# Adding the squares of two feature tiles on GpSimd before the FFN's norm statistics (8 cores, attention + FFN block)

## The chip, the cores and the metric

The kernel runs on all 8 cores of one Trainium2 chip. Each core handles two of the sixteen sequences and shares nothing with the others. The metric is the device time in microseconds of the slowest core. Engines are named as in the profile: PE is TensorE, ACT is ScalarE, DVE is VectorE, POOL is GpSimd, SP is the engine that issues DMAs.

## The reference

Input X is 16 sequences x 2048 positions x 1024 features, f32. One attention layer (softmax over the query axis, causal mask), a residual and a layer norm come first; then an FFN of three blocks, a residual and a last layer norm. The part that the change touches is the first half of each FFN block:

```python
for blk in range(3):
    i0, i1 = (2 * blk, 2 * blk + 1)
    y = _qlora_linear(h, qweights[i0], scales[i0], biases[i0], lora_a[i0], lora_b[i0])
    y = _layernorm(y, ln_gamma[blk], ln_beta[blk])
    y = jax.nn.gelu(y, approximate=False)
    y = _qlora_linear(y, qweights[i1], scales[i1], biases[i1], lora_a[i1], lora_b[i1])
    h = y + h
```

with `_layernorm` = (x - mean) / sqrt(var + 1e-5) * gamma + beta over the 1024 features. The weights are dequantised from 4-bit integers, with the LoRA product added.

## The kernel before, in words

The kernel writes one list of instructions for each engine (class `Queue`) in the order of the Python program, with semaphore waits. Each engine runs its list in order. All SBUF data lies in one large tensor, POOLT, so the profile shows that name for nearly everything; PSUM is eight banks of 128x512 f32, `ps0` to `ps7`, taken and given back through `bank_take` and `bank_give`.

First the attention runs for both sequences, with the dequantisation of the FFN weights between its matmuls. From about 600 us of the trace the FFN runs: for sequence g = 0, 1 and block n = 0, 1, 2 (lines 1161 to 1198) a y1 stage of four tiles and then a y2 stage (n < 2) or a y3 stage (n = 2) of four tiles. A tile t is 512 positions by all 1024 features, kept with features on the partitions as eight feature tiles of 128x512.

`y1(t, n)` (line 960) does the first linear layer of a block. The weights have been centred over the features, so the output has mean zero and the norm needs only the sum of squares. For each feature tile o it does this, one "group":

- `pre` (line 944) may take one scale step from a queue: DVE multiplies a feature tile of an earlier tile by 1/sqrt(var) (`step`, line 986, a bf16 by an f32 operand, both in SBUF). It does so for three of four groups.
- eight matmuls accumulate the feature tile in a bank (line 1001).
- ACT evicts it with the bias into FY as bf16 (line 1005).
- DVE squares it into one of five bf16 buffers FSQ (line 1010).
- `post` (line 955) issues ACT's Gelu of the scaled tile.
- `after_groups(3, ...)` (lines 195 and 1012) sets a due time three groups on for the statistic matmul `stat_mm` (line 966): ones (each 1/1024) times the square, so that the mean of the squares accumulates in one bank over the eight feature tiles, on all partitions. It is thus issued after the second group behind its own. FSQ is free again when it is done.

After the eighth statistic matmul, which is issued after the second group (o = 1) of the next tile, `finish` (line 976) puts Ln and Exp on ACT, giving 1/sqrt(var + eps). ACT loads an activation table before Ln and again before the next Gelu. One group later the eight scale steps join the queue. So the first tile of a stage has no scale steps beside it, the second gets its first ones in its fourth group, and later tiles have a backlog.

`split_res(t)` (line 1061) queues eight more DVE subtractions per tile in block n = 2, for the next tiles' groups. `y2` (line 1026) adds the second linear layer to the residual; in block n = 1 GpSimd adds the first residual (line 1052). `y3` (line 1068) computes the last layer with the positions on the partitions and the final norm. GpSimd issues the output DMAs (line 1143), and in the attention stage multiplies the dequantised weights (lines 441 and 443) and scales the attention output (line 729). At the start of the second sequence ACT casts the input tiles to bf16 (`cast_piece`, line 819).

SBUF: F_SQ (line 51) has room for five buffers of 256 words. A_MU (line 37) holds the mean rows MR of the attention. `p_att` is the attention's last matmul.

Of the kernel before, what the change touches and what calls it, by code (L numbers as in the profile page):

```python
# [12 lines left out]
ALU = mybir.AluOpType  # L13
# [5 lines left out]
EC = 8  # L19
# [17 lines left out]
A_MU = 49408  # L37
# [89 lines left out]
def build_program():  # L127
# [19 lines left out]
    with ExitStack() as ctx:  # L147
# [6 lines left out]
        ps = [ctx.enter_context(nc.psum_tensor(f"ps{i}", [128, 512], F32))  # L154
              for i in range(8)]
# [7 lines left out]
        b16v = lambda a, n: plb[:, 2 * a:2 * a + n]  # L163
        i32v = lambda a, n: pli[:, a:a + n]
        col = lambda c: sm[:, c:c + 1]
        ones_b, eye_b, mask_b = cb[:, 0:128], cb[:, 128:256], cb[:, 256:384]
# [5 lines left out]
        def newsem():  # L172
            semn[0] += 1
            return ctx.enter_context(nc.semaphore(f"s{semn[0]}"))

        pe, dve, act, pool, sp = (Queue(newsem()) for _ in range(5))
# [5 lines left out]
        def bank_take():  # L182
            return free.pop(0)

        def bank_give(b, *toks):
            free.append((b, toks))
# [8 lines left out]
        def after_groups(n, fn):  # L195
            due.append((groups[0] + n, fn))
            due.sort(key=lambda d: d[0])
# [5 lines left out]
        def group_end(u):  # L203
            groups[0] += 1
            units[0] += u
            run_due()
            if pieces and (groups[0] % 2 == 0 or len(pieces) > 4):
                pieces.pop(0)()
            while slots_bg and slots_bg[0][0] <= units[0]:
                slots_bg.pop(0)[1]()  # L210
# [5 lines left out]
        def mm(out, lhsT, rhs, start, stop, *after, sig=False):  # L216
            return pe.put(lambda e: e.matmul(out, lhsT, rhs, start=start, stop=stop),  # L217
                          *after, sig=sig)

        def a_act(out, in_, func, *after, bias=0.0, scale=1.0, acc=None):  # L220
            return act.put(lambda e: e.activation(out, in_, func, bias=bias, scale=scale,  # L221
                                                  accum_out=acc), *after)

        def v_tt(out, a, b, op, *after):
            return dve.put(lambda e: e.tensor_tensor(out, a, b, op), *after)  # L225
# [97 lines left out]
        b, fr = bank_take()  # L323
# [17 lines left out]
        for h in range(2):  # L341
            bk = [bank_take() for _ in range(EC)]
            for o in range(EC):
                for et in range(EC):
                    p = mm(ps[bk[et][0]][:], WK[o][:, et * 128:(et + 1) * 128],
                           WQ[o][:, h * 512:(h + 1) * 512], o == 0, o == EC - 1,
                           k_wk[o], k_wq[h][o], *(bk[et][1] if o == 0 else ()),
                           sig=o == EC - 1)
# [446 lines left out]
        FW = [[b16v(F_W[s] + c * 512, 1024) for c in range(EC)] for s in range(2)]  # L795
        FRS = [f32v(a, 512) for a in F_RS]
        FSQ = [b16v(F_SQ + s * 256, 512) for s in range(5)]
        FXR = [f32v(F_XR + s * 512, 512) for s in range(4)]
        FOUT = [f32v(a, 1024) for a in F_OUT]
        s_fh = [slot() for _ in range(4)]  # L800
# [125 lines left out]
        p_att = last_pv[0]  # L926
# [5 lines left out]
        fy_free[1] = (rg_free[0], p_att)  # L932
        fy_free[2], fy_free[3] = (p_att,), (p_att,)
        frs_free = [(p_att,)] * 4
        fsq_free = [p_att] * 5
        act_att = (act.sem, act.n)
        cnt = {"sq": 0, "rs": 0, "xr": 0, "out": 0, "fo": 0}
        finals = []
# [5 lines left out]
        def pre(rate, res_rate):  # L944

            credit[0] = min(credit[0] + rate, 1.75)
            if gel_q and credit[0] >= 1.0:
                credit[0] -= 1.0
                gel_now.append(gel_q.pop(0)())
            credit[1] = min(credit[1] + res_rate, 1.75)  # L950
            if res_q and credit[1] >= 1.0:
                credit[1] -= 1.0
                res_q.pop(0)()

        def post():

            while gel_now:
                gel_now.pop(0)()

        def y1(t, n):  # L960
            w = 2 * n
            s = w % 2
            sb = [None]
            k_g[t] = [None] * EC

            def stat_mm(o, q, tok):
                if o == 0:
                    sb[0], fr = bank_take()
                else:
                    fr = ()  # L970
                p = mm(ps[sb[0]][:], ones_b, FSQ[q], o == 0, o == EC - 1, tok, *fr, sig=True)
                fsq_free[q] = p
                if o == EC - 1:
                    finish(p)

            def finish(p):
                i = cnt["rs"] % 4
                cnt["rs"] += 1
                assert frs_free[i] is not None
                tl = a_act(FRS[i], ps[sb[0]][:], AF.Ln, p, *frs_free[i], bias=col(S_EPS))  # L980
                bank_give(sb[0], tl)
                te = a_act(FRS[i], FRS[i], AF.Exp, tl, scale=-0.5)
                frs_free[i] = None

                def step(o):
                    tm = v_tt(FY[t][o], FY[t][o], FRS[i], ALU.mult, te)
                    if o == EC - 1:
                        frs_free[i] = (tm,)

                    def gelu():  # L990
                        k_g[t][o] = a_act(FY[t][o], FY[t][o], AF.Gelu, tm, bias=bet(n, o),
                                          scale=gam(n, o))
                    return gelu
                after_groups(1, lambda: gel_q.extend(
                    [lambda o=o: step(o) for o in range(EC)]))

            for o in range(EC):
                pre(0.75, 1.0)
                b, fr = bank_take()
                for c in range(EC):  # L1000
                    p = mm(ps[b][:], FW[s][c][:, o * 128:(o + 1) * 128], FHB[t][c],
                           c == 0, c == EC - 1, k_fw[w][c], k_hb[t][c],
                           *(fr if c == 0 else ()), sig=c == EC - 1)
                late = sq_free if (cnt["sq"] == 4) else ()
                ty = a_act(FY[t][o], ps[b][:], AF.Identity, p, k_fb,
                           *(fy_free[t] if o == 0 else ()), *late, bias=fbc(w, o))
                bank_give(b, ty)
                q = cnt["sq"] % 5
                cnt["sq"] += 1
                tq = v_tt(FSQ[q], FY[t][o], FY[t][o], ALU.mult, ty, fsq_free[q])  # L1010
                post()
                after_groups(3, lambda o=o, q=q, tq=tq: stat_mm(o, q, tq))
                group_end(8)
            fw_free[s] = (p,)
            fhb_free[t] = (p,)
# [10 lines left out]
        def y2(t, n, g):  # L1026
# [4 lines left out]
            for o in range(EC):  # L1031
# [15 lines left out]
                if n == 1:  # L1047
                    q = cnt["xr"] % 4
                    cnt["xr"] += 1
                    kx = sp.dma(s_xr[q], FXR[q], x1s[g, t, :, o * 512:(o + 1) * 512],  # L1050
                                *xr_free[q])
                    tr = pool.put(lambda e, h=h, q=q: e.tensor_tensor(h, h, FXR[q], ALU.add),  # L1052
                                  kx, hb[o], th)
# [107 lines left out]
        for g in range(NSEQ):  # L1161
            for n in range(NBLK):
                k_res = {t: [None] * EC for t in range(4)} if n == 1 else (k_res if n else {})
                k_lo = {t: [None] * EC for t in range(4)}
                for t in range(4):
                    if g == 0 and n == 0:
                        if t == 0:
                            load_h(0, 2)
                            load_h(0, 3)
                        if t in (1, 2):  # L1170
                            for i in range(2):
                                after_groups(1 + 2 * i, lambda t=t, i=i: cast_h(t + 1, i))
                    y1(t, n)
                    if n == 0 and g == 0 and t == 1:

                        while pieces:
                            pieces.pop(0)()
                        xr_free = [(rg_free[1],)] * 4
                        fout_free = [(rg_free[2],), (rg_free[2],), (rg_free[3],), (rg_free[3],)]
                    if n == 2:  # L1180
                        split_res(t)
# [88 lines left out]
```

How the kernel before makes its waits and increments, by code:

```python
    def emit(self, e, last):  # L108
        for todo, fn, sem, by in self.items:
            for s, v in todo:
                e.wait_ge(s, v)
            inst = fn(e)
            if sem is not None:
                inst.then_inc(sem, by)
        for s, v in last:
            e.wait_ge(s, v)
```

## Time and profile before

| | us |
|---|---|
| three runs, slowest core | 1354.38, 1379.65, 1473.52 |
| median of the three | 1379.65 |
| span of the profiled execution, slowest core (core 1) | 1347.5 |
| spans of the eight cores | 1335.3 to 1347.5 |

| engine | busy us | share of the span |
|---|---|---|
| PE | 1300.4 | 97% |
| ACT | 709.7 | 53% |
| DVE | 699.3 | 52% |
| POOL | 383.4 | 28% |

The span goes from the first to the last instruction. The profiled execution's own time is not listed beside it; the lowest of the runs is 6.9 us above its span. A busy time counts the time in which the engine has an instruction in work. Matmuls are pipelined: one of 512 columns is listed with about 380 ns, while the next starts some 216 ns after it, so start times tell more than lengths. In the timelines a row that ends in "x8" is eight instructions of one kind in a row; its second number is the time from the first start to the last end.

### The profile page before, as it was taken

What the parts mean: (1) busy time and instruction counts of PE and PEld (TensorE: products, weight loads), DVE (VectorE), ACT (ScalarE), POOL (GpSimd) and SP (SyncE); (2) the same over time, 40 slices, a digit from 0 to 9 for tenths busy, and PEclk for the clock granted to TensorE, in tenths of its full rate; (3) what the DMA queues carried; (4) which work ended last, traced back from release to release, by engine and by line L of the source; (5) the groups of instructions that cost most, each with busy time, mean ns of one, the idle gap of its engine ahead of it and who ended that gap; (6) DMA issues with size and microseconds to landing.
All of it is one profiled execution on the core that took longest, in us unless ns stands there. A gap on an engine that the chain in (4) does not pass through costs nothing.

```text
span 1347.5 us, 21063 instructions; the slowest of 8 cores (1335.3 to 1347.5 us)
## 1 busy us (share of the span) xinstructions
PE 1300.4 (97%) x6740; PEld 607.0 (45%) x6740; DVE 699.3 (52%) x1429; ACT 709.7 (53%) x1072; POOL 383.4 (28%) x304
## 2 busy tenths in 40 slices
PE   5999999998989999999999999999999999999998
PEld 2444444443434544444444444445544444444454
DVE  2235556542254456445553484577535524745774
ACT  2233126652202265536864884676678648846853
POOL 0132544665853356330000057001100000570010
PEclk9998999998999899999999999999999999999999
DMA  8967546898956345693101056016731010560023
GB/s 253 187 195 230 178 148 157 245 273 247 293 169 209 128 157 187 218 326 153 63 0 63 1 177 199 1 63 203 250 111 63 1 63 1 167 190 19 1 104 147
DMA packets 71370, 196.80 MB, mean 146 GB/s; under 512 B 6032, under 2 KB 14816, under 8 KB 68192
## 3 DMA queue, kind: packets, MB, share of 16 engines
q1 hardware_dynamic: 51520, 141.66, 33.5%
q0 software_dynamic: 19456, 53.62, 13.5%
q8 instruction: 57, 0.93, 0.3%
q14 instruction: 49, 0.40, 0.1%
q10 hardware_dynamic: 288, 0.19, 0.1%
HBM read 158.85 MB, written 46.15 MB: 152 GB/s over the span
## 4 chain that ended last, share of the span: by engine, by line
PE 79%; DMA 7%; DVE 3%; ACT 3%; issue 3%; POOL 2%; SPq 1%; DVEq 0%; ACTq 0%; POOLq 0%
PE ps L217 79%; ACT POOLT L221 3%; DMA weffs<-POOLT 2%; DMA POOLT<-sc_t 2%; DVE POOLT L225 1%; DMA POOLT<-wq 1%; POOL POOLT L729 1%; DMA POOLT<-lb_h 1%; DVE SM L1094 1%; SPq L105 1%; DMA POOLT<-x1s 1%; POOL POOLT L443 1%; DVE SM L234 0%; POOL POOLT L441 0%; ACT L221 0%
## 5 line engine op out<-in xcount | busy, mean ns | idle before, releaser
L217 PE MATMUL ps<-POOLT 128*128 128x512 bf16 (+3 forms) x5600 | 1231.9, 375 | 16.0 <-ACT POOLT L268 5.5
L217 PEld LDWEIGHTS ps<-POOLT 128*128 128x128 bf16 (+1 forms) x5600 | 532.0, 98 | 649.6 <-issue 73.6
L221 ACT ACTIVATE POOLT<-ps,SM 128x512 bf16<-128x512 f32 (+4 forms) x396 | 263.2, 682 | 278.5 <-PE ps L217 181.9
L225 DVE TENSOR_TENSOR POOLT<-POOLT 128x512 bf16<-128x512 bf16 (+2 forms) x456 | 251.9, 590 | 201.3 <-ACT POOLT L221 178.5
L225 DVE TENSOR_TENSOR POOLT<-ps,POOLT 128x512 bf16<-128x512 f32 (+1 forms) x186 | 123.4, 687 | 152.7 <-PE ps L217 111.3
L1052 POOL TENSOR_TENSOR POOLT<-POOLT 128x512 f32<-128x512 f32 x64 | 89.8, 1424 | 353.7 <-DMA POOLT<-x1s 346.1
L221 ACT ACTIVATE POOLT<-POOLT 128x512 bf16<-128x512 f32 (+3 forms) x186 | 125.7, 686 | 120.9 <-DVE POOLT L225 67.4
L221 ACT ACTIVATE POOLT<-POOLT,SM 128x512 bf16<-128x512 f32 (+2 forms) x120 | 109.7, 917 | 132.8 <-DVE SM L228 92.6
L221 ACT ACTIVATE POOLT<-POOLT,CF 128x512 bf16<-128x512 bf16 x192 | 154.9, 808 | 44.3 <-DVE POOLT L225 43.2
L234 DVE SCALAR_TENSOR_TENSOR POOLT<-ps,SM,POOLT 128x512 f32<-128x512 f32 x128 | 96.0, 750 | 81.0 <-PE ps L217 80.4
L443 POOL TENSOR_TENSOR POOLT<-POOLT 128x1024 f32<-128x1024 f32 x48 | 113.0, 2355 | 28.0 <-DMA POOLT<-sc_t 23.7
L217 PE MATMUL ps<-POOLT,CB 128*128 128x512 bf16 (+2 forms) x336 | 98.3, 381 | 15.8 <-ACT POOLT L221 7.6
L441 POOL TENSOR_SCALAR POOLT<-POOLT 128x1024 f32<-128x1024 int32 x48 | 50.2, 1045 | 166.0 <-DMA POOLT<-qw_t 165.7
L105 POOL DMA_DIRECT2D out<-POOLT x28 | 15.0, 535 | 246.0 <-ACT POOLT L221 246.0
L729 POOL TENSOR_TENSOR POOLT<-POOLT 128x1024 f32<-128x1024 f32 x28 | 65.9, 2360 | 33.0 <-ACT POOLT L221 32.8
L633 DVE TENSOR_REDUCE SM<-ps 128x1 f32<-128x512 f32 (+3 forms) x80 | 48.7, 611 | 37.7 <-PE ps L217 37.0
L221 ACT ACT_TABLE_LOAD x49 | 62.9, 1283 | 10.2 <-DVE POOLT L225 3.9
L1094 DVE BATCH_NORM_STATS2 SM<-ps 128x6 f32<-128x512 f32 x64 | 43.7, 693 | 20.7 <-PE ps L217 19.3
L228 DVE TENSOR_SCALAR POOLT<-ps,SM 128x512 bf16<-128x512 f32 (+1 forms) x36 | 26.9, 755 | 47.9 <-PE ps L217 47.4
L217 PEld LDWEIGHTS ps<-POOLT,CB 128*128 128x128 bf16 (+2 forms) x336 | 25.3, 95 | 55.4 <-issue 35.0
L217 PEld LDWEIGHTS ps<-CB,POOLT 128*128 128x128 bf16 x512 | 34.0, 98 | 15.1
L105 POOL DMA_DIRECT2D weffs<-POOLT x48 | 28.3, 590 | 40.8 <-ACT POOLT L221 26.2
(56 smaller groups left out, 280.6 us busy)
## 6 DMA issues: line engine op xcount, KB each, us to landing
POOLT<-qw_t SPq DMA_DIRECT2D x48, 512.0 KB, 5.1
POOLT<-sc_t SPq DMA_DIRECT2D x48, 512.0 KB, 6.5
POOLT<-weffs SPq DMA_DIRECT2D x24, 1024.0 KB, 7.7
POOLT<-xt SPq DMA_DIRECT2D x16, 1024.0 KB, 10.7
x1s<-POOLT POOLq DMA_DIRECT2D x16, 1024.0 KB, 8.2
POOLT<-x1s SPq DMA_DIRECT2D x8, 2048.0 KB, 12.3
POOLT<-x1s SPq DMA_DIRECT2D x64, 256.0 KB, 3.4
out<-POOLT POOLq DMA_DIRECT2D x28, 512.0 KB, 4.5
```

What stands on the lines that cost most here:

```text
L105: self.items.append((todo, lambda e: e.dma_start(out=out, in_=in_), slot.sem, 16))
L217: return pe.put(lambda e: e.matmul(out, lhsT, rhs, start=start, stop=stop), *after, sig=sig)
L221: return act.put(lambda e: e.activation(out, in_, func, bias=bias, scale=scale, accum_out=acc), *after)
L225: return dve.put(lambda e: e.tensor_tensor(out, a, b, op), *after)
L228: return dve.put(lambda e: e.tensor_scalar(out, a, s1, s2, op0, op1), *after)
L234: return dve.put(lambda e: e.scalar_tensor_tensor(out, a, s, b, op0, op1, accum_out=acc, reverse1=rev), *after)
L441: t = pool.put(lambda e: e.tensor_scalar(q, i32v(a, 1024), 1.0 / 7.5, -1.0, ALU.mult, ALU.add), dq_ld[s][0])
L443: dq_ab[s] = pool.put(lambda e: e.tensor_tensor(q, q, f32v(a + 1024, 1024), ALU.mult), t, dq_ld[s][1])
L633: t = dve.put(lambda e, b=b, lo=lo, n=n: e.tensor_reduce(col(ro + n), ps[b][:, lo:512], AX.X, ALU.max, negate=True), p)
L729: ta = pool.put(lambda e: e.tensor_tensor(r3, r3, rr, ALU.mult), t, *k_r)
L1052: tr = pool.put(lambda e, h=h, q=q: e.tensor_tensor(h, h, FXR[q], ALU.add), kx, hb[o], th)
L1094: tb.append(dve.put(lambda e, b=b, k2=k2, fo=fo: e.bn_stats(sm[:, fo + 6 * k2:fo + 6 * k2 + 6], ps[b][:]), p, *fin_free[i]))
```

## The change

The square buffers become seven; the two new ones lie over A_MU. In `y1` every second feature tile (o = 1, 3, 5, 7) issues on GpSimd an in-place bf16 add of its square buffer into that of the feature tile before, and the statistic matmul is issued for the pair, with the due time counted from the second of the two. The second buffer of a pair is free after the add, the first after the matmul. The accumulation starts at o = 1.

```diff
@@ line 797
         FSQ = [b16v(F_SQ + s * 256, 512) for s in range(5)]
+        FSQ += [b16v(A_MU + s * 256, 512) for s in range(2)]
@@ line 935
-        fsq_free = [p_att] * 5
+        fsq_free = [p_att] * 7
@@ line 963, y1
             sb = [None]
             k_g[t] = [None] * EC
 
+            pair = []
+
             def stat_mm(o, q, tok):
-                if o == 0:
+                if o == 1:
                     sb[0], fr = bank_take()
                 else:
                     fr = ()
-                p = mm(ps[sb[0]][:], ones_b, FSQ[q], o == 0, o == EC - 1, tok, *fr, sig=True)
+                p = mm(ps[sb[0]][:], ones_b, FSQ[q], o == 1, o == EC - 1, tok, *fr, sig=True)
                 fsq_free[q] = p
@@ line 1004, y1
                 late = sq_free if (cnt["sq"] == 4) else ()
+                first = o % 2 == 0
                 ty = a_act(FY[t][o], ps[b][:], AF.Identity, p, k_fb,
                            *(fy_free[t] if o == 0 else ()), *late, bias=fbc(w, o))
                 bank_give(b, ty)
-                q = cnt["sq"] % 5
+                q = cnt["sq"] % 7
                 cnt["sq"] += 1
                 tq = v_tt(FSQ[q], FY[t][o], FY[t][o], ALU.mult, ty, fsq_free[q])
                 post()
-                after_groups(3, lambda o=o, q=q, tq=tq: stat_mm(o, q, tq))
+                if first:
+                    pair[:] = [q, tq]
+                else:
+                    q0, tq0 = pair
+                    tp = pool.put(lambda e, a=FSQ[q0], b=FSQ[q]: e.tensor_tensor(a, a, b, ALU.add),
+                                  tq0, tq)
+                    fsq_free[q] = tp
+                    after_groups(3, lambda o=o, q0=q0, tp=tp: stat_mm(o, q0, tp))
                 group_end(8)
```

## Rows read from the trace of the kernel before

**Rows 1.** Page, part 1 (busy us, share, instructions) and part 4 (chain, by engine)

```profile
PE 1300.4 (97%) x6740; PEld 607.0 (45%) x6740; DVE 699.3 (52%) x1429; ACT 709.7 (53%) x1072; POOL 383.4 (28%) x304
...
PE 79%; DMA 7%; DVE 3%; ACT 3%; issue 3%; POOL 2%; SPq 1%; DVEq 0%; ACTq 0%; POOLq 0%
```

**Rows 2.** Spans and granted clocks of the cores, the slowest one

```profile
core 1: 1347.5 us, clock 0.988
```

**Rows 3.** Busy by stretch: stages y1 n=1, n=2, g=0; engines, PEclk, DMA, GB/s

```profile
717.00:779.00 62.00, 61.08 (x283) 27.53 (x282) 22.54 (x47) 44.15 (x61) 0.00 (x0) 1.00 0.10 35
...
836.00:898.00 62.00, 61.09 (x284) 27.55 (x282) 36.56 (x71) 44.16 (x61) 1.27 (x1) 1.00 0.10 35
```

**Rows 4.** Groups by form: matmuls with a matrix of CB (busy, mean ns, idle before)

```profile
L217 PE MATMUL ps<-POOLT,CB 128*128 128x512 bf16 x208 | 77.3, 379 | 6.4 <-DVE POOLT L225 6.4
```

**Rows 5.** Timeline of PE, fourth y1 tile of g=0, n=1 (start us, us, ...)

```profile
766.15 0.38 PE L217 MATMUL ps<-POOLT,CB 128*128 128x512 bf16 x1
...
772.20 1.89 PE L217 MATMUL ps<-POOLT 128*128 128x512 bf16 x8
774.54 0.38 PE L217 MATMUL ps<-POOLT,CB 128*128 128x512 bf16 x1 [0.46 <-DVE POOLT L225]
...
782.31 0.38 PE L217 MATMUL ps<-POOLT,CB 128*128 128x512 bf16 x1
```

**Rows 6.** Timeline of PE, second tile of the same stage

```profile
734.46 0.38 PE L217 MATMUL ps<-POOLT,CB 128*128 128x512 bf16 x1
...
750.00 0.38 PE L217 MATMUL ps<-POOLT,CB 128*128 128x512 bf16 x1
```

**Rows 7.** GpSimd's lines 1052 and 441: duration ns min/median/max, first and last start

```profile
L1052 POOL TENSOR_TENSOR POOLT<-POOLT x64: 1258/1271/1767, 788.6 to 1208.7; 128x512 f32<-128x512 f32 x64
...
L441 POOL TENSOR_SCALAR POOLT<-POOLT x48: 1034/1040/1107, 83.2 to 534.8; 128x1024 f32<-128x1024 int32 x48
```

**Rows 8.** Chain in order of time, 720 to 790 us (start us, us, what)

```profile
773.97 0.43 DVE POOLT L225
774.41 0.14 issue
```

**Rows 9.** Timelines of DVE and POOL, start of y2, n=1

```profile
788.65 1.77 DVE L225 TENSOR_TENSOR POOLT<-POOLT 128x512 bf16<-128x512 bf16 x1
...
788.61 1.26 POOL L1052 TENSOR_TENSOR POOLT<-POOLT 128x512 f32<-128x512 f32 x1 [161.86 <-DMA POOLT<-x1s]
...
789.84 1.72 POOL L1052 TENSOR_TENSOR POOLT<-POOLT 128x512 f32<-128x512 f32 x1
```

**Rows 10.** Timelines of DVE and POOL, first squares of y1, n=2

```profile
837.11 0.81 DVE L225 TENSOR_TENSOR POOLT<-POOLT 128x512 bf16<-128x512 bf16 x1 [1.76 <-ACT POOLT L221]
...
836.37 1.27 POOL L1052 TENSOR_TENSOR POOLT<-POOLT 128x512 f32<-128x512 f32 x1 [0.46 <-ACT POOLT L221]
```

**Rows 11.** Timeline of ACT, the fourth tile of rows 5

```profile
766.41 0.69 ACT L221 ACTIVATE POOLT<-ps,SM 128x512 bf16<-128x512 f32 x1 [0.55 <-PE ps L217]
...
767.82 1.28 ACT L221 ACT_TABLE_LOAD   x1
...
770.43 0.67 ACT L221 ACTIVATE POOLT<-ps,SM 128x512 bf16<-128x512 f32 x1
...
773.13 1.25 ACT L221 ACTIVATE POOLT<-ps,SM 128x512 bf16<-128x512 f32 x2
```

**Rows 12.** Timeline of DVE, the scale step behind that tile's fourth square

```profile
774.32 0.68 DVE L225 TENSOR_TENSOR POOLT<-POOLT 128x512 bf16<-128x512 bf16 x1
```

**Rows 13.** Timeline of DVE, the second tile of rows 6

```profile
739.82 1.02 DVE L225 TENSOR_TENSOR POOLT<-POOLT 128x512 bf16<-128x512 bf16 x2
...
744.11 0.43 DVE L225 TENSOR_TENSOR POOLT<-POOLT 128x512 bf16<-128x512 bf16 x1 [0.25 <-ACT POOLT L221]
```

**Rows 14.** Timeline of DVE, fourth y1 tile of n=2, g=0

```profile
892.62 7.38 DVE L225 TENSOR_TENSOR POOLT<-POOLT 128x512 bf16<-128x512 bf16 x14 [1.67 <-ACT POOLT L221]
```

**Rows 15.** Timeline of PE, first y1 tile of g=1, n=0

```profile
982.33 0.38 PE L217 MATMUL ps<-POOLT,CB 128*128 128x512 bf16 x1 [0.54 <-DVE POOLT L225]
```

## The prediction

> **What bounds the kernel now.** I read the page first: TensorE (PE) is busy for 97% of the span and makes up 79% of the chain that ended last, while GpSimd (POOL) is at 28% [rows 1]. Next the cores: the slowest has 1347.5 us at a mean granted clock of 0.988, so the clock gives nothing to explain [rows 2]. Then the busy times by stage. The change touches only the y1 stages of the FFN (six of them: three blocks by two sequences, four tiles each, eight groups of eight matmuls a tile). In both stages shown PE is busy 61 of 62 us, ACT about 44 and VectorE (DVE) 22.5 in a plain block but 36.6 in the last block of a sequence, whose residual subtractions (split_res) run there; GpSimd does next to nothing [rows 3]. PE sets the pace here, so matmuls taken away count in full, unless something new makes PE wait.
>
> The statistic matmuls are in the group of 208 with the ones matrix (192 of them, 16 from the attention), and that group shows PE idle for 6.4 us in all, waiting for a DVE result [rows 4]. So the path to the statistic is tight already in places. The timeline of PE says where: in the fourth tile of a y1 stage a group starts at 772.20, its statistic matmul would follow 1.73 us later, at 773.93, and starts only at 774.54, 0.61 late; the next group starts 0.22 after it [rows 5]. From the statistic matmul at 766.15 to the one a tile later, at 782.31, are 16.16 us, where the undisturbed tile has 15.54 (734.46 to 750.00), which is eight times 1.942 [rows 5, 6]. Such a wait comes in the third and the fourth tile of each stage: 12 tiles.
>
> **What is removed.** 96 of 192 statistic matmuls go. By the start-to-start times one costs 0.22 us, so an undisturbed tile falls from 15.54 to 14.68: 8 x 1.73 + 4 x 0.22, a saving of 0.86. Over 24 tiles that is 20.7 us, if nothing waits.
>
> **What is added.** A two-input add on GpSimd for each pair, 96 in all. No row has a bf16 add there. The nearest is the f32 add of the same 128x512 size: 1.27 us median. A one-input GpSimd operation on 1024 elements takes 1.04, so about 0.5 to 0.6 for 512, is the lower bound; 1.77, the longest of the same add, the upper [rows 7]. I take 1.27, since that row has the same count of inputs and elements; a gain below 0.5 I exclude, since two inputs are read instead of one.
>
> Its hand-over costs also count: between the end of a DVE operation and the matmul that waits for it the chain shows 0.14, from 774.41 [rows 8]. So from the end of the second square to the matmul it was 0.14 and becomes 0.14 + 1.27 + 0.14. The matmul comes three groups after the second square's group as before, but those groups now carry fewer statistic matmuls, so it is due sooner as well: the distance shrinks while the path grows.
>
> **The port.** Squares and the scale steps before Gelu (line 986) each read two SBUF operands. While GpSimd added from 788.61 to 789.87, a DVE scale step that started at 788.65 took 1.77 and ended 0.55 after the add; the next add then took 1.72 instead of 1.27 [rows 9]; alone such a step takes 0.68 [rows 12]. A lone square beside an add took 0.81 where 0.43 is usual [rows 8] (it ended at 837.92, 0.28 after the add's end at 837.64) [rows 10]. So these operations exclude one another: an add makes DVE stand still, and waits for the DVE operation that is in work. In rows 9 the two take turns. The Trainium skill ("SBUF — State Buffer", section "Who interferes with whom") says the same: a DVE instruction with two SBUF inputs and a GpSimd instruction that reads SBUF exclude each other for the whole instruction, the one that issued first keeping the ports. The trace agrees, by those 1.77 us; the rule also leaves open whether DVE operations that follow each other without a gap let GpSimd in, which is a rival below. The skill's "GPSIMD Engine Reference", section "Engine selection", speaks against the change: it sends elementwise adds to VectorE, as GpSimd is about twice as slow for two inputs. Here the f32 add's 1.27 against 0.68 for a DVE one agrees.
>
> **One tile by the clock.** I call S the start of the last statistic matmul of the previous tile; it is issued after the second group of the current one. Take the fourth tile, S = 766.15. ACT evicts group 1 at 766.41, does a Gelu, loads a table (767.82), does Ln and Exp, evicts group 2 (770.43), loads a table again, does a Gelu, and evicts group 3 at 773.13, that is S + 6.98, though its matmuls were long done; all this hangs on S and not on the speed of PE, so it does not get shorter [rows 11]. The square of group 3 then runs from 773.97 for 0.43, to S + 8.25 [rows 8]. The next DVE operation is a scale step that follows at once and ends about 0.60 later [rows 12]. The add waits for it: it runs from S + 8.85 to 10.12 and the matmul starts at S + 10.26. It is due at S + 0.22 + 4 x 1.73 + 0.22 = S + 7.34. PE loses 2.92 where it lost 0.61. The next pairs: the square of group 4 is held to 10.12 by the add, a scale step, the square of group 5 and another scale step follow, the second add runs from about 12.2 to 13.45, and its matmul at 13.6 is before its due time, 10.26 + 0.22 + 3.45 = 13.93. The third, from 16.07 to 17.34, gives 17.48 against 17.59. So the tile takes 14.68 + 2.92 = 17.6 us instead of 16.16: **1.44 more**, for all that its four matmuls are gone.
>
> The second tile has no Gelu ahead of its Ln. Its group-3 square ends at 740.25 (739.82 and 0.43), S + 5.8, the scale step behind it at about S + 6.44, so the add ends at 7.71 and the matmul starts at 7.85, 0.51 late; group 5's square starts at 744.11, S + 9.65, ends at 10.08, the scale step at 10.7, the matmul is at 12.1 against 11.5 [rows 13]. 14.68 + 0.51 + 0.6 = 15.8 against 15.54: **0.24 more**. The first tile has no scale steps: from the end of its square to the matmul there is 1.55 and it is in time, so it **saves 0.86**.
>
> A plain stage thus costs -0.86 + 0.24 + 2 x 1.44 = +2.3; four of them +9.
>
> **The last blocks.** In the third block eight subtractions of about 0.6 a tile join DVE's queue, ahead of the squares: in the fourth tile DVE ran 14 operations without a gap for 7.38 us from 892.62 [rows 14]. Its load, 8 x 0.43 + 6 x 0.6 + 8 x 0.6 = 11.8, fits into 16; with four adds of 1.27 that shut it out it is 17 us, more than the tile had. By the same schedule the second pair's matmul starts at S + 14.8 (0.86 late), the third's at 18.7 (0.27 late), so tiles three and four take 18.7 against 16.16, 2.6 more; the second takes by the same sums about 17.4 against 15.54, 1.9 more. With the first tile's -0.86 the stage costs 6.2; two of them 12.5. In the second sequence's first tile ACT has four casts queued and PE waited already at 982.33 [rows 15]; I count its saving of 0.86 as lost and one more us: +1.9.
>
> **The sum.** 9 + 12.5 + 1.9 = 23.4 us slower. What is moved costs nothing: the two new buffers lie on the mean rows of the attention (A_MU), and wait for p_att like the other five, which is over by then; the bank is taken a group later, and no row shows PE waiting for a bank of this stage. The second square of a pair gives its buffer back at the add, and seven buffers are seven groups, 12 us. GpSimd's own queue in y1 holds only a few DMA issues, so the adds queue behind nothing.
>
> The span is 1347.5; the lowest of the runs is 1354.4, and I take 6.9 as what lies around the span. The sum is made on 1354.4: 1354.4 + 23.4 = **1377.8 us**, say 1378, or 1.7% slower. The median of the three runs, 1379.65, is 25 above the execution that I can read; a median like that would stand as much above my number.
>
> **Rivals.**
> (a) *PE keeps its pace.* Were the statistic never late, the kernel would save 20.7 us: 1334. For it: PE bounds the stage, GpSimd is free. Against: the 0.61 of rows 5 exists before anything is added. Chance 0.05.
> (b) *The add is light.* If a bf16 add takes 0.7, the fourth tile's matmul starts at S + 9.7: 2.35 late, tile 17.0, +0.87; the second tile -0.35; a plain stage +0.5, a last one about +2.6, in all 7 with no loss in the cast tile: 1362. For it: half the bytes. Against: the cost per element of the two-input row is twice that of the one-input row. Chance 0.22.
> (c) *GpSimd is let in only when DVE has a gap.* Then the add of the fourth tile waits for the whole run of four DVE operations, to S + 9.8, its matmul starts at 11.2, 3.85 late, and a tile costs 2.4 more instead of 1.44; in the last blocks the run does not end before about S + 12.7, the matmul starts at 14.1, 6.8 late, 6.5 more a tile, 4 in the second. Sum: 4 x (-0.86 + 0.5 + 2 x 2.4) + 2 x (-0.86 + 4 + 2 x 6.5) = 18 + 32 = 50: 1404, slower. For it: the gapless runs of rows 14. Against: rows 9, where they alternate. Chance 0.23.
> (d) *The other side of no change*, faster by a little: the add gets in before the scale step (0.6 sooner) and is also light. The fourth tile's matmul is then 1.9 late, +0.4; the second saves 0.8; a plain stage -0.8, a last one about 0: 1351. It decides once square-to-matmul is under about 1.1 us instead of the 2.15 that I have. Chance 0.06.
> The forecast itself has 0.44; its own range is 1365 to 1390.
>
> **How the numbers follow.** The range reaches from (d) to (c): 1350 to 1406. A measurement of this kernel can tell about 2% from no change, 27 us. Faster by more than that needs more than all 20.7: 0.02. Slower by it: all of (c) and about a quarter of the forecast, 0.23 + 0.12 = 0.35. The rest, 0.63, is within.
>
> **What would show it.** 96 fewer matmuls in the group of 208; 96 adds of 128x512 bf16 on GpSimd near 1.3 us; PE's idle time before the statistic matmuls up from 6 to some 40 us, put down to POOL; DVE operations of y1 that take over 1 us; the longest waits in the third and fourth tile of a stage, 2 to 3 us each, at the second pair. I am wrong if the adds take under 0.8 us, if PE's idle time in y1 stays under 10 us, or if the wait stands at every pair.

## The result, and the profile after

The changed kernel takes **1378.09 us** (median of four executions, 1373.41 to 1378.75). The kernel before takes 1367.02 us in the median of its four executions beside these, two of which were disturbed and are left out of the comparison. The ratio after to before is **1.0198, 95% interval 1.0168 to 1.0228**. That is 2%, or about 27 us slower on 1351. The profiled execution took 1378.75 us, with a span of 1377.2 on its slowest core, core 2, against 1347.5 on core 1.

The page of the changed kernel, its parts 1 and 4 (they answer to [rows 1]):

```profile
PE 1292.3 (94%) x6644; PEld 599.1 (43%) x6644; DVE 726.8 (53%) x1429; ACT 710.9 (52%) x1072; POOL 518.5 (38%) x400
...
PE 71%; ACT 7%; DMA 6%; issue 5%; DVE 5%; POOL 5%; SPq 1%; DVEq 0%; ACTq 0%; POOLq 0%
```

The 96 matmuls are gone and the 96 adds are there. PE has lost 8 points of the chain, and they went to ACT, DVE, POOL and issue: a path through the other engines now sets the pace in places. The groups by form, changed kernel (line 1020 is the add; they answer to [rows 4] and [rows 7]):

```profile
L1020 POOL TENSOR_TENSOR POOLT<-POOLT 128x512 bf16<-128x512 bf16 x96 | 135.3, 1409 | 391.9 <-DVE POOLT L225 391.9
...
L217 PE MATMUL ps<-POOLT,CB 128*128 128x512 bf16 x112 | 41.0, 378 | 44.3 <-POOL POOLT L1020 43.9
```

PE stood 6.4 us before statistic matmuls; now it stands 44.3 us, and 43.9 of them wait for the add. The timeline of PE in the fourth y1 tile of g=0, n=1 (the tile of [rows 5]), with the start of the tile before it:

```profile
754.86 0.38 PE L217 MATMUL ps<-POOLT,CB 128*128 128x512 bf16 x1
...
764.86 0.38 PE L217 MATMUL ps<-POOLT,CB 128*128 128x512 bf16 x1 [2.50 <-POOL POOLT L1020]
765.07 5.30 PE L217 MATMUL ps<-POOLT 128*128 128x512 bf16 x16
...
770.21 0.38 PE L217 MATMUL ps<-POOLT,CB 128*128 128x512 bf16 x1
...
773.88 0.38 PE L217 MATMUL ps<-POOLT,CB 128*128 128x512 bf16 x1
...
783.88 0.38 PE L217 MATMUL ps<-POOLT,CB 128*128 128x512 bf16 x1 [2.50 <-POOL POOLT L1020]
...
791.22 0.38 PE L217 MATMUL ps<-POOLT,CB 128*128 128x512 bf16 x1
```

Two things are to be seen. In the fourth tile S, the start of the last statistic matmul of the tile before, is 773.88. The second pair's matmul starts at S + 10.0, after a wait of 2.50, and the tile ends at 791.22: 17.34 us, where the kernel before took 16.16. The third tile, with the same wait of 2.50, took 19.02 (754.86 to 773.88). Its missing 1.68 us lie behind the wait: from 764.86 to 770.21 are 5.35 us for the same sixteen matmuls and one more that take 3.67 elsewhere. The busy times by stretch (length, engines, then the granted clock) say why:

```profile
762.00:764.80 2.80, 0.36 (x2) 0.00 (x0) 2.12 (x3) 2.08 (x4) 1.47 (x1) 1.00 0.00 0
764.80:768.20 3.40, 3.34 (x11) 1.39 (x12) 1.73 (x4) 1.71 (x3) 1.47 (x1) 0.70 0.00 0
```

After PE had stood still, its granted clock fell to the lower of its two levels, 1.2 GHz, for part of this stretch and of the next; eleven matmuls fit where sixteen do at 2.4 GHz. In the FFN such a fall of 3.4 us came seven times on this core and four to six times on the others; the kernel before had none there on any core. Each costs 1.7 us. Not every long wait has one behind it: in the fourth tile, after the same 2.50 us, the clock stayed up.

The FFN can also be compared alone, on all eight cores, which takes out what differs in the attention: from the end of the attention's last matmul with the 32-column matrix of CB (595.50 on this core) to the end of the trace it takes 772.7 to 781.7 us, 776.3 in the mean, where the kernel before took 748.9 to 751.9, 749.6 in the mean. So the change costs a typical core 26.7 us there, and core 2, with the most falls, 32. This length is called the FFN's length below.

The chain in order of time through the fourth tile's wait, changed kernel (start, us, what; compare [rows 8]):

```profile
781.70 0.44 DVE POOLT L225
...
782.27 1.48 POOL POOLT L1020
783.74 0.14 issue
783.88 8.15 PE ps L217 x37
```

This is the path that was priced: the square, the hand-over, the add, the hand-over, the matmul.

### The profile page after: what moved, and what is told of

Read it like the earlier page. It is cut to its first block, busy times and chain, and to the rows that moved or that the text cites. A ratio compares the mean times of both kernels' runs of the same rounds, so it can differ in the third digit from the quotient of the medians.

```text
span 1377.2 us, 21025 instructions; the slowest of 8 cores (1360.0 to 1377.2 us)
## 1 busy us (share of the span) xinstructions
PE 1292.3 (94%) x6644; PEld 599.1 (43%) x6644; DVE 726.8 (53%) x1429; ACT 710.9 (52%) x1072; POOL 518.5 (38%) x400
## 4 chain that ended last, share of the span: by engine, by line
PE 71%; ACT 7%; DMA 6%; issue 5%; DVE 5%; POOL 5%; SPq 1%; DVEq 0%; ACTq 0%; POOLq 0%
PE ps L217 71%; ACT POOLT L221 5%; DVE POOLT L225 3%; POOL POOLT L1020 2%; DMA weffs<-POOLT 2%; ACT L221 2%; POOL POOLT L729 1%; DMA POOLT<-wq 1%; DMA POOLT<-lb_h 1%; DMA POOLT<-x1s 1%; DVE SM L1105 1%; DMA POOLT<-qw_t 1%; POOL POOLT L443 1%; SPq L105 1%; POOL POOLT L441 0%
## 5 line engine op out<-in xcount | busy, mean ns | idle before, releaser
L217 PE MATMUL ps<-POOLT 128*128 128x512 bf16 (+3 forms) x5600 | 1227.1, 377 | 17.6 <-DMA POOLT<-lb_h 5.5
L225 DVE TENSOR_TENSOR POOLT<-POOLT 128x512 bf16<-128x512 bf16 (+2 forms) x456 | 283.3, 661 | 203.0 <-ACT POOLT L221 195.6
L1020 POOL TENSOR_TENSOR POOLT<-POOLT 128x512 bf16<-128x512 bf16 x96 | 135.3, 1409 | 391.9 <-DVE POOLT L225 391.9
L443 POOL TENSOR_TENSOR POOLT<-POOLT 128x1024 f32<-128x1024 f32 x48 | 113.3, 2361 | 26.7 <-DMA POOLT<-sc_t 23.5
L217 PE MATMUL ps<-POOLT,CB 128*128 128x512 bf16 (+2 forms) x240 | 62.2, 381 | 53.7 <-POOL POOLT L1020 43.9
L217 PEld LDWEIGHTS ps<-POOLT,CB 128*128 128x128 bf16 (+2 forms) x240 | 15.9, 94 | 88.8 <-issue 80.6
L234 DVE SCALAR_TENSOR_TENSOR POOLT<-POOLT,ps 128x512 f32<-128x512 f32 x48 | 31.0, 683 | 35.0 <-POOL POOLT L443 25.6
## 6 DMA issues: line engine op xcount, KB each, us to landing
POOLT<-x1s SPq DMA_DIRECT2D x8, 2048.0 KB, 11.3
```

The costliest lines, as they stand in the source:

```text
L234: return dve.put(lambda e: e.scalar_tensor_tensor(out, a, s, b, op0, op1, accum_out=acc, reverse1=rev), *after)
L443: dq_ab[s] = pool.put(lambda e: e.tensor_tensor(q, q, f32v(a + 1024, 1024), ALU.mult), t, dq_ld[s][1])
L1020: tp = pool.put(lambda e, a=FSQ[q0], b=FSQ[q]: e.tensor_tensor(a, a, b, ALU.add), tq0, tq)
```

## The experiments

Ten kernels ran. The first four move the matmul or take the add away. The same things are counted in each: PE's waits in the FFN, and the falls of its clock there. "Theory A" in the expectations is that only the path square, add, matmul against the due time counts; "theory B" that the adds slow VectorE through the shared port; "theory C" that the falls of the clock are part of the loss.

**Due later, five groups.**

```diff
-                    after_groups(3, lambda o=o, q0=q0, tp=tp: stat_mm(o, q0, tp))
+                    after_groups(5, lambda o=o, q0=q0, tp=tp: stat_mm(o, q0, tp))
```

> The change, with the statistic matmul of a pair issued five groups after its second square's group instead of three. Theory A (the path square, add, matmul is longer than the time until the matmul is due, and only the due time matters): the path needs about S + 10.3 in the worst tile and the matmul is due some 3.5 us later than before, so PE's 43.9 us of waits for the add go to under 3 us and the clock stays at its upper level in the FFN; what is left is the 20.7 us saved and the 6 to 8 us of waits that the kernel before had: 1322 to 1330 us. Theory B (the adds slow VectorE through the shared port, and its queue sets the pace): the waits move to other places and the time stays over 1350 us, the last blocks of a sequence above all.

Ratio to the kernel before 0.9941 (0.9915 to 0.9967), most executions near 1342 us: the loss of 27 us is turned into a gain of 8, with the same adds on the same port. As the sole cause, theory B falls. But theory A had promised 12 to 20 us more. The waits before the statistic are 7.2 us; the rest is elsewhere, in PE's waits of this kernel (total, times, longest) and its timeline at the start of y3 (first the waits, then the timeline):

```profile
PE ps L217 <- ACT POOLT L221: 8.8, 5, 3.1
PE ps L217 <- POOL POOLT L1020: 7.2, 9, 1.8
```

```profile
907.38 1.89 PE L217 MATMUL ps<-POOLT 128*128 128x512 bf16 x8 [1.12 <-ACT POOLT L221]
...
912.84 2.69 PE L217 MATMUL ps<-POOLT 128*128 128x512 bf16 x8 [3.13 <-ACT POOLT L221]
```

With the statistic later, Ln and the Gelus of the last tiles are later too, and y3 waits for them; behind the wait of 3.13 the clock fell, twice on every core.

**Due later, four groups** (the same line with 4).

> As before, but four groups instead of three. Theory A: the square of the pair's second tile is no longer the one that stands behind Ln, Exp and two table loads in the same way; by the schedule of one tile every pair is ready within 0.3 us of its due time: 1325 to 1335 us, PE idle for the add under 8 us in all. Theory B: over 1355 us.

Its executions spread too far for a ratio (the two lowest are 1337.4 and 1347.1 us), so this run is inconclusive on the time. Its profile has PE waiting 11.3 us for adds where under 8 were expected, and up to 2.1 us for a Gelu in y3.

**No add.** The statistic takes only the first square of each pair, so half of the sum of squares is left out; the run is there for its time alone.

```diff
-                    tp = pool.put(lambda e, a=FSQ[q0], b=FSQ[q]: e.tensor_tensor(a, a, b, ALU.add),
-                                  tq0, tq)
+                    tp = tq
```

> The change without the GpSimd add: the statistic is made of the first square of each pair only (half of the sum of squares is left out), the matmul still waits for the second square. It shows what four matmuls fewer are worth with no add behind the square. Theory A: only the third and fourth tile of a stage wait, about 1.0 us each at the second pair instead of 2.5; tiles one and two save 0.86, three and four 0.43, so 15 us under the kernel before: 1335 us. If the removed matmuls were not on the path that sets the end, it would stay near 1350 us.

0.9912 (0.9887 to 0.9937), median 1337.0: 12 us under the kernel before, 41 under the change. PE waits 13.2 us, mostly 0.89 in a third or fourth tile and never over 1.75, and the clock never fell in the FFN:

```profile
L217 PE MATMUL ps<-POOLT,CB 128*128 128x512 bf16 x112 | 41.1, 379 | 13.2 <-DVE POOLT L225 13.2
```

So the removed matmuls are on the path that sets the end. 96 x 0.216 = 20.7 us go, 7 come back as waits, because the matmul is due sooner.

**The add on VectorE.**

```diff
-                    tp = pool.put(lambda e, a=FSQ[q0], b=FSQ[q]: e.tensor_tensor(a, a, b, ALU.add),
-                                  tq0, tq)
+                    tp = v_tt(FSQ[q0], FSQ[q0], FSQ[q], ALU.add, tq0, tq)
```

> The change with the add on VectorE in place of GpSimd, waiting for the squares on the same queue. Theory A: the path grows by about 0.45 to 0.6 us instead of 1.5, the second pair of tiles three and four waits 1.5 to 1.7 us: a tile of 16.1 to 16.3 as in the kernel before; the first two save 0.8: about 10 us under the kernel before, 1338 to 1343 us. Theory B expects about the same or less, since the port is free; if VectorE's load in the last blocks is what counts, 96 more operations of 0.43 there leave it at 1350 us or above.

0.9991 (0.9968 to 1.0014): no difference to the kernel before, 10 us less than expected from theory A. The third and fourth tiles of the first blocks wait 1.63 and 1.50 us, as expected, but those of the last blocks 2.1 and 2.2 and one tile of the first stage 2.8, and the total is 24.3 us; six of eight cores had a fall of the clock or two. Taking the add from GpSimd to VectorE thus gives back the whole loss of 27 us, through 20 us of waits and most of the falls behind them.

**PE kept at work during the wait.**

```diff
+                if o == 3 and t >= 2:
+                    bx, fx = bank_take()
+                    for i in range(10):
+                        px = mm(ps[bx][:], ones_b, cb, True, True, *(fx if i == 0 else ()),
+                                sig=i == 9)
+                    bank_give(bx, px)
```

> The change, with ten idle matmuls of 512 columns (the product goes to a free bank and is not used) ahead of the second pair's statistic matmul in the third and fourth tile of each stage, where PE waited 2.5 us for the add: they take 2.16 us of that wait. Theory C (after long waits PE's granted clock falls to 1.2 GHz for 3.4 us, seen six times in the slowest core's FFN and never in the kernel before, and each time costs 1.7 us): PE no longer stands still there, only the 3.9 us waits at the start of each sequence are left, the falls go from 3 to 6 a core to at most 2, and the kernel becomes 4 to 7 us faster though it does more work: 1371 to 1374 us. Rival: the clock falls for another reason, the time stays at 1378 us or rises a little.

1.0168 (1.0149 to 1.0187), median 1372.6. The kernel does 120 matmuls more than the change and is 5 us faster. The waits fall from 43.9 to 17.4 us, and the falls from four to seven a core to one or two, all at the first tiles of the two sequences, which were not filled (waits of 3.9 us, and of 2.8 on the slowest core). The timeline of PE here shows the idle matmuls in the wait's place (its window begins behind the first of the ten), and the whole stretch has the upper clock, where the change has 0.96 (below the timeline the stretches by engine of this kernel, and then of the changed one; the granted clock is the third number from the end):

```profile
761.82 2.11 PE L217 MATMUL ps<-CB 128*128 128x512 bf16 x9
764.26 0.38 PE L217 MATMUL ps<-POOLT,CB 128*128 128x512 bf16 x1 [0.34 <-POOL POOLT L1026]
```

```profile
750.00:790.00 40.00, 38.85 (x179) 17.44 (x179) 19.63 (x35) 30.23 (x41) 13.65 (x10) 1.00 0.06 15
```

```profile
750.00:792.00 42.00, 36.53 (x161) 15.96 (x160) 19.57 (x35) 30.64 (x42) 14.24 (x10) 0.96 0.06 17
```

(The expectation counted six falls on the slowest core; the one behind the first wait, at 608.75, makes seven.) The two ratios, 1.0168 and 1.0198, have intervals that overlap, so the 5 us alone would not settle it. The FFN's length does: 768.8 to 773.2 us on the eight cores, 770.6 in the mean, is 5.7 under the change, and four falls fewer a core at 1.7 us would be 6.8. Theory C holds: none of the twelve filled waits had a fall behind it on any core, so the clock falls because PE stood still, and this is part of the loss.

**The adds beside, without a reader.** To the kernel before, with seven buffers:

```diff
+                elif cnt["sq"] > 8:
+                    q0, tq0 = prev_sq
+                    fsq_add[q0] = fsq_add[q] = pool.put(
+                        lambda e, a=FSQ[q0], b=FSQ[q]: e.tensor_tensor(SCR, a, b, ALU.add),
+                        tq0, tq, vhl_free[0], last_add[0])
```

> The kernel before with its eight statistic matmuls, and beside them GpSimd adds each pair of squares into a scratch buffer that nobody reads (seven square buffers; not in the very first tile). It prices the adds' hold on the shared port alone. Theory A (path): tiles of the first two blocks keep 15.5 and 16.2 us; only the last blocks, where VectorE's queue is full, wait more: 0 to 6 us over the kernel before, so 1351 to 1357 us. Theory B (port): most of the 27 us, so 1370 us or more.

1.0073 (1.0046 to 1.0101), about 10 us: more than theory A's 6, far from theory B's 20. The FFN's length says the same, 9.9 us more in the mean of the cores. PE's waits rise from 6.4 to 13.8 us, most of it in the last blocks, where three waits a tile of 0.4 to 0.8 stand instead of one of 0.46. That explains some 8 of the 10 us. So the adds beside VectorE's work are a real cost, and the smaller one.

**Pairs in two blocks only.** The third block keeps its eight direct matmuls.

```diff
-                if first:
+                if n == 2:
+                    after_groups(3, lambda o=o, q=q, tq=tq: stat_mm(o, q, tq))
+                elif first:
@@
-                    after_groups(3, lambda o=o, q0=q0, tp=tp: stat_mm(o, q0, tp))
+                    after_groups(5, lambda o=o, q0=q0, tp=tp: stat_mm(o, q0, tp))
```

> Pairs due five groups later in the first two blocks of a sequence, eight direct statistic matmuls due after three groups as before in the third block, where VectorE is full and the last stage needs its Gelus early. Theory A: 16 tiles save 0.86 us each (13.8), the first two blocks' waits fall from 4.6 to about 2.5, the third block is as before: about 16 us under the kernel before, 1335 us, under the 1342 us of pairs everywhere. If the loss of the last blocks was not at VectorE, it comes out at 1342 us like that.

**0.9886 (0.9863 to 0.9908)**, median 1334.7 us, as expected; it beats both kernels. PE waits 3.9 us before the statistic, and no core had a fall in the FFN:

```profile
L217 PE MATMUL ps<-POOLT,CB 128*128 128x512 bf16 x144 | 53.2, 379 | 3.9 <-POOL POOLT L1023 2.3 <-DVE POOLT L225 1.6
```

**The last pairs early.** Pairs everywhere, `after_groups(3 if n == 2 and t == 3 and o >= 5 else 5, ...)`.

> Pairs everywhere, due five groups later, but in the last tile of the third block the last two pairs are due after three, so that Ln and the Gelus of that tile come as early as before. Theory A: the 3.1 and 1.1 us waits of the last stage for a Gelu, two of each, go back to 0.8 and 0.6, and the clock fall behind them goes too: 8 us under pairs due five groups later everywhere, 1334 us.

A miss: 0.9963 (0.9947 to 0.9979), median 1345.7. The Gelu waits in y3 did go back to 0.8 and 0.6. But the third pair of that tile, due early now, met the same chain of Ln, Exp and two table loads, which by the later due time of the tile before had moved to groups 4 and 5. The timeline of PE, and below it the stretches by engine with the granted clock, third number from the end:

```profile
890.54 0.38 PE L217 MATMUL ps<-POOLT,CB 128*128 128x512 bf16 x1
897.11 0.58 PE L217 MATMUL ps<-POOLT,CB 128*128 128x512 bf16 x1 [6.19 <-POOL POOLT L1020]
```

```profile
890.00:897.00 7.00, 0.92 (x4) 0.18 (x2) 4.05 (x6) 6.15 (x10) 1.86 (x2) 0.88 0.71 248
897.00:902.00 5.00, 4.89 (x18) 2.39 (x19) 4.54 (x7) 2.06 (x3) 1.47 (x1) 0.50 0.21 76
```

One wait of 6.2 us twice in the kernel, and 6.8 us at the lower clock that begin in it (the 0.88 of the first stretch) and end about 5 us behind it. I had checked the end of that tile's path and not the pair in front of it.

**The kernel before, due later.** Eight matmuls, no adds, seven buffers, `after_groups(5 if n < 2 else 3, ...)`.

> The kernel before, all eight statistic matmuls and no adds, seven square buffers, with the statistic matmul due after five groups in the first two blocks (three in the third). It takes apart what the later due time and the pairs are each worth in the version with pairs in two blocks (1335 us). Theory A: only the first two blocks' 4.6 us of waits go, about 5 to 6 us by start times: 1344 to 1347 us; the pairs are then worth the other 10 us or so. If the later due time were what brings all of it, 1336 us.

Its executions spread too far for an interval; the two lowest are 1344.7 and 1344.8 us, beside 1348.9 to 1356.1 for the kernel before. In the profile PE's waits for the statistic are 1.5 us. The FFN's length splits the gain: 749.6 us in the mean before, 743.0 with the later due time alone (742.9 to 743.2 on the eight cores), 732.7 with the pairs in two blocks as well (732.5 to 733.1). So about 6.6 us come from the due time and 10.3 from the pairs; this rests on one profiled execution of each kernel, which the eight cores agree in.

**Pairs in two blocks, the add on VectorE.** The edits of the two kernels above together.

> Pairs due after five groups in the first two blocks, third block as before, with the adds on VectorE in place of GpSimd. Theory A (only a path that ends after the due time costs anything): the adds are off the path either way, VectorE has room in these blocks, and the shared port is no longer contended: the same as with GpSimd, 1333 to 1337 us, with fewer small waits. If GpSimd's freeing of VectorE mattered here, it is slower by 3 us or more.

0.9864 (0.9836 to 0.9893), median 1332.4 us. By the ratios it cannot be told from GpSimd's 0.9886. The FFN's length shows a small difference: 729.8 to 730.1 us on every core, against 732.5 to 733.1. Once the matmul is due late enough, the choice of the engine is worth 2.7 us (0.2%), in favour of VectorE, and no longer 27. PE's waits in the FFN are 3.8 us with the adds on VectorE and 5.8 with GpSimd, which is most of it.

## Why the prediction was right or wrong

The number was 1378 and the measurement 1378.09; that they agree to 0.1 us is luck. The change was forecast as 23.4 us slower and was about 27. The base was wrong: I took 6.9 us as what lies around the span, though the profiled execution's own time was not listed. In every execution on record whose spans are known the time is 1.5 to 1.7 us above the longest span. On the right base, 1349, the same sum gives 1372.4. The direction was right and the priced path is really there, but it is only about half of the loss. The chances were worse than the number: I gave 0.63 to a change within 2% and 0.35 to more, and it came out on the bound.

**The step that failed** is two terms put at nothing. "So the clock gives nothing to explain" left out the falls of PE's clock, 8.9 us on a typical core (5.25 falls) and 12 on the slowest. "So the adds queue behind nothing" left out what queues behind them, 3.9 us. In their place stood too high a price for VectorE's queue in the last blocks (12.5 us forecast, about 7 measured).

*Saving.* Right. The first tiles take 14.67 us where 14.68 was worked out, and the run with no add gained what was left of 20.7 after its waits.

*The add.* Taken at 1.27 from the f32 row, it takes 1.15 when DVE leaves the port free:

```profile
L1020 POOL TENSOR_TENSOR POOLT<-POOLT x96: 1146/1467/1999, 598.8 to 1301.4; 128x512 bf16<-128x512 bf16 x96
```

Its median is 1.47, since it also waits for the scale step that follows the square. I had put the time from the end of the square to the add's own work at 0.60; it is 0.14 of hand-over and these 0.32. From square to matmul there are 1.75 us instead of the 2.01 of my sum (the 2.15 in rival (d) does not fit that sum either).

*The tiles.* The fourth took 17.34 (forecast 17.6), the second 15.50 (15.8: 739.36 to 754.86), both 0.3 less, by the two terms just named. In the last blocks the second took 15.85 against a forecast of 17.4: this was the worst of the tiles. The forecast is 2.7 us above an undisturbed tile; the trace has two waits, of 0.64 and 0.21:

```profile
869.28 0.38 PE L217 MATMUL ps<-POOLT,CB 128*128 128x512 bf16 x1 [0.64 <-POOL POOLT L1020]
...
873.33 0.38 PE L217 MATMUL ps<-POOLT,CB 128*128 128x512 bf16 x1 [0.21 <-POOL POOLT L1020]
```

The third took 18.46 (18.7), and 18.08 in the second sequence. So a plain stage cost 1.5 instead of 2.3 and a last one about 3.5 instead of 6.2, without the clock.

*The clock: the larger term put at nothing.* That the clock gives nothing to explain was true of the kernel before and not of the one to come: seven falls at 1.7 us are 12 us on the slowest core. The run with idle matmuls in the wait shows the cause. What decides which long waits have a fall behind them, here two in five, is open.

*GpSimd's queue: the other term.* "GpSimd's own queue in y1 holds only a few DMA issues, so the adds queue behind nothing." The adds queue behind nothing, but something queues behind them. At the start of the first stage the timeline of POOL, changed kernel, shows the first add waiting 10.73 us for its squares, and behind it the last rescale of the attention (line 729), which in the kernel before was done at 592.64:

```profile
598.79 2.00 POOL L1020 TENSOR_TENSOR POOLT<-POOLT 128x512 bf16<-128x512 bf16 x1 [10.73 <-DVE POOLT L225]
600.75 2.53 POOL L729 TENSOR_TENSOR POOLT<-POOLT 128x1024 f32<-128x1024 f32 x1
```

The Ln of the attention's own norm (line 711) overwrites what that rescale reads and waits for it, and the evictions of y1 stand behind the Ln on ACT:

```profile
603.38 0.69 ACT L221 ACTIVATE POOLT<-ps,SM 128x512 f32<-128x512 f32 x1 [3.53 <-POOL POOLT L729]
```

PE waited 3.87 us at 608.75, and its clock fell behind it; so it did on every core. I named what is queued ahead of the moved work and not what is behind it.

*The cast tile* of the second sequence: 1 us of new wait was expected, and 3.88 stood there on core 2, where core 1 had 0.54 before. Much of this is not the change. A cast waited 4.91 us for its input that arrived from memory, with the evictions behind it, and the add behind those. The same is found in the kernel before on its core 7, where PE waited 2.64 us (first row: changed kernel, core 2; second row: kernel before, core 7):

```profile
996.06 1.06 ACT L221 ACTIVATE POOLT<-POOLT 128x1024 bf16<-128x1024 f32 x1 [4.91 <-DMA POOLT<-x1s]
...
979.43 1.06 ACT L221 ACTIVATE POOLT<-POOLT 128x1024 bf16<-128x1024 f32 x1 [5.21 <-DMA POOLT<-x1s]
```

In the kernel before PE waits there up to 1.2 us on seven cores and 2.6 on one; in the changed kernel 0.5 to 1.6 on six, 3.1 and 3.9 on two. In the mean of the cores that is 1.1 us more, which is about what was forecast; the slowest core is the one that had the longest wait.

*The ledger.* On core 2 the FFN grew by 32 us against core 1 of the kernel before. Off it: 20.7 saved. On it: 43.9 less 6.4 of waits, about 2 more by start times (rows 5: 0.61 for a listed 0.46; 26 waits against 14), and 12 of the clock. That makes 31. Put by places, the same 32 are about 13 in the quiet stages (forecast 21.7), 3.9 in the first tile (0), 3.3 in the cast tile (1, and the loss of its saving), and 12 of the clock (0). The errors stood against each other.

*The rivals.* (a), PE keeps its pace, did not occur; its 20.7 us exist, and pairs in two blocks collect about half of them. (b), a light add, did not: 1.15 and not 0.7; nor did (d), which wanted less than 1.1 from square to matmul, where 1.75 stood. (c), GpSimd let in only at a gap, is refuted by the fourth tile of the third block: DVE ran nine operations without a gap until 910.22, and the add, ready at 904.17, was done at 905.64, in the midst of them.

```profile
903.60 6.62 DVE L225 TENSOR_TENSOR POOLT<-POOLT 128x512 bf16<-128x512 bf16 x9 [1.67 <-ACT POOLT L221]
...
904.17 1.47 POOL L1020 TENSOR_TENSOR POOLT<-POOLT 128x512 bf16<-128x512 bf16 x1 [5.09 <-DVE POOLT L225]
```

The Trainium skill ("SBUF — State Buffer", section "Who interferes with whom") has the one that issues first keep the ports for the whole instruction. The trace agrees for single instructions, by 1.47 against 1.15; the run of nine shows that a gapless queue does not keep them from instruction to instruction.

## What to carry to other kernels

Work that moves to a slower engine costs nothing only if its result comes before the bound engine asks for it: write down both times, the length of the path and the moment of need, for the worst place of the pattern, here behind a table load. Where the path is longer, ask for the result later before giving up the saving; that turned 27 us lost into 8 gained, and 16 once the fullest block kept its old form. When an in-order queue gets a new instruction that waits, look behind it as well as ahead, and count a wait of the matmul engine of two microseconds or more as longer than it is, since the clock may fall; here a filled wait was cheaper than an empty one. And take the time around the span from the execution that was profiled, not from another one.

## What the hardware showed that was not expected

- After standing still for two to four microseconds PE often ran at 1.2 GHz for 3.4 us, a loss of 1.7 us each; at the two waits of 6.2 us it was 6.8. It does not follow every such wait: of the changed kernel's 106 waits of 2.4 us or more in the FFN, over the eight cores, 42 had a fall behind them and 64 had none, one of 3.23 at 644.76 on core 2 among them. All sixteen waits of 3.13 in the kernel with five groups had one. The shortest wait with a fall was 2.06, in the kernel with four groups.
- Kernels whose waits in the FFN stayed under 1.8 us (no add, adds beside, both with pairs in two blocks, the kernel before due later) had no fall there on any of their eight cores. Nor had the kernel before, whose one longer wait was 2.64 us, on core 7.
- Idle matmuls put into such a wait made the FFN 5.7 us shorter in the mean of the cores.
- A bf16 add of 128x512 on GpSimd takes 1.15 us alone, against 1.26 for f32: half the bytes save a tenth.
